# Routing tokens to experts in three waves of tiles, with lists of block numbers

**Profiler page.** How to read it: one execution, slowest core, us unless ns; L and a number is a source line. 1 busy time by engine, 2 the same in 40 slices (tenths; PEclk the granted TensorE clock), 3 DMA queues, 4 the chain that set the end, 5 groups by cost and what they waited for, 6 DMA issues and landing times.

```text
span 387.1 us, 5791 instructions
## 1 busy us (share of the span) xinstructions
PE 302.7 (78%) x1625; PEld 208.5 (54%) x1625; DVE 212.5 (55%) x800; ACT 135.6 (35%) x428; POOL 150.0 (39%) x242
## 2 busy tenths in 40 slices
PE   0899999979998879677169299968999999137860
PEld 0366676556863644344053256536888887035750
DVE  4355455334621746476135845544776555079996
ACT  1266767552010741654021000002555555115420
POOL 1339989760030004162400477750665555300000
PEclk9999999999998965578669799996999999758995
DMA  6969930000079200000100122224455541390014
GB/s 168 271 128 302 274 118 3 0 3 0 2 216 266 51 0 0 0 2 1 48 5 1 41 103 102 98 92 136 139 157 173 157 145 63 79 365 2 1 52 166
DMA packets 36074, 38.02 MB, mean 98 GB/s; under 512 B 5182, under 2 KB 31679, under 8 KB 36034
## 3 DMA queue, kind: packets, MB, share of 16 engines
q1 hardware_dynamic: 31650, 29.04, 26.5%
q0 software_dynamic: 3408, 8.43, 6.2%
q10 hardware_dynamic: 976, 0.08, 0.2%
HBM read 21.88 MB, written 16.57 MB: 99 GB/s over the span
## 4 chain that ended last, share of the span: by engine, by line
PE 20%; DVE 10%; POOL 9%; issue 6%; DMA 5%; SPq 0%; ACT 0%; POOLq 0%; DVEq 0%
PE psU L2458 9%; POOL XS L2346 4%; PE psY L2476 4%; POOL XS L2354 4%; DMA XY<-YS 3%; DVE GT L2750 2%; PE psG L2448 2%; DVE X L2766 2%; DVE Y L2779 2%; DVE X L2771 2%; DVE GT L2746 1%; PE psY L2468 1%; PE psG L2382 1%; PE psU L2382 1%; POOL YS L2362 1%
## 5 line engine op out<-in xcount | busy, mean ns | idle before, releaser
L2362 POOL DMA_INDIRECT YS<-XY,IB x39 | 38.4, 984 | 36.6 <-DVE IB L2713 20.3
L2458 PE MATMUL psU<-WGU,XT 128*128 x156 | 42.2, 395 | 0.0
L2565 ACT COPY XT<-psG 128x256 f32<-128x256 f32 x39 | 14.7, 378 | 58.4 <-PE psG L2448 58.4
L1190 POOL TENSOR_SCALAR UU<-UU,rs 128x257 f32<-128x257 f32 x32 | 29.8, 932 | 0.0
L2458 PEld LDWEIGHTS psU<-WGU,XT 128*128 128x128 f32 x156 | 28.0, 200 | 2.5 <-issue 0.2
L1355 ACT ACTIVATE UU<-UU,nm 128x129 f32<-128x129 f32 x64 | 28.4, 452 | 0.7 <-DVE nm L1464 0.7
L1464 DVE CUSTOM_DVE_ANT_0 UU<-psS,BI 128x129 f32<-128x129 f32 x64 | 19.1, 356 | 16.5 <-PE psS L1243 16.5
L2346 POOL DMA_INDIRECT XS<-AI,SI x16 | 15.7, 983 | 30.4 <-DVE SI L2671 25.8
L1189 POOL TENSOR_SCALAR UU<-UU,rs 128x129 f32<-128x129 f32 x32 | 19.6, 612 | 15.9 <-DVE rs L1474 15.7
L2476 PE MATMUL psY<-WD,HT 128*128 x78 | 23.4, 384 | 0.0
L2721 DVE TENSOR_SCALAR LK<-psU 128x128 f32<-128x128 f32 x39 | 11.4, 291 | 21.5 <-PE psU L2458 21.5
(11 more groups left out here) (318 smaller groups left out, 701.6 us busy)
## 6 DMA issues: line engine op xcount, KB each, us to landing
XS<-PZ SPq DMA_DIRECT2D x1, 5011.5 KB, 21.2
XY<-XS SPq DMA_DIRECT2D x39, 128.5 KB, 2.3
YR<-YS SPq DMA_DIRECT2D x2, 1028.0 KB, 6.9
BI<-in_bias SPq DMA_DIRECT2D x4, 512.0 KB, 8.9
X<-in_x SPq DMA_DIRECT2D x2, 768.0 KB, 11.2
out_dram<-X SPq DMA_DIRECT2D x3, 512.0 KB, 3.0
WGU<-YS SPq DMA_DIRECT2D x1, 1028.0 KB, 10.3
XY<-YS SPq DMA_DIRECT2D x1, 1028.0 KB, 12.4
```

The costliest lines, as they stand in the source:

```text
L1190: pool.tensor_scalar(U[:, he, W1:WU], U[:, he, W1:WU], rs[:, d, 2 * he + 1:2 * he + 2], None, ALU.mult).then_inc(n_done, 1)
L2362: pool.indirect_dma_start(YS[:, :], bass.IndirectOffsetOnAxis(ap=IB[:, b, n:n + 1], axis=0), YB[i][:, n, :], None, bounds_check=2 * NTOK - ...
L2458: mm = pe.matmul(psU[b % 2][:, n * D:(n + 1) * D], XT[b % 2][:, k, n * P:(n + 1) * P], WGU[:, k, bass.ds(which[b], 1), :].rearrange("p a m ...
```

**Timings so far.**

| | us |
|---|---|
| median of 3 runs (lowest to highest) | 387.33 (384.84 to 390.05) |
| the profiled execution's own time | 388.88 |
| its span, first to last instruction | 387.1 |
| TensorE busy in the span (matmuls) | 302.7 (78%) |
| VectorE busy | 212.5 (55%) |
| ScalarE busy | 135.6 (35%) |
| GpSimd busy | 150.0 (39%) |
| TensorE busy, 238 to 260 us | 19.68 of 22 |
| TensorE busy, 260 to 266 us | 3.34 of 6, granted clock 0.66 |
| TensorE busy, 290 to 326 us | 36.00 of 36, granted clock 1.00 |

**Task.**

```python
scores = softmax(logits)                       # 2048 x 8
topk_w, topk_idx = top_k(scores, 2)
topk_w = topk_w / (topk_w.sum(-1) + 1e-20)
gp = leaky(x @ w_gate[e]); up = x @ w_up[e]    # 256 -> 128, for each expert e
y_all[e] = (gp * up) @ w_down[e]               # 128 -> 256
y = (y_all[topk_idx] * topk_w).sum(1)
y = y + leaky(x @ sw_gate) * (x @ sw_up) @ sw_down     # shared, 256 -> 256 -> 256
```

**Change tried.** Tiles are scattered in three waves: tiles 0 to 7, 8 to 11 and 12 to 15, both choices of each. READY says how many blocks a wave is sure to complete: 9, 17, and all 39 at the end. For each wave VectorE makes a list of the experts (EBI) and of the first slots (STI) of its blocks, the whole blocks first. The first list is made before the shared network's first HH, the others after its third and fifth job. TensorE makes two more counts. SyncE reads each block's slot from STI and loads from there. TensorE reads 17 expert numbers in the shared network and the other 22 in its expert loop. The results' transfers count on two semaphores of three buffers each instead of one for each buffer.

```diff
+TRIO = 3
+WAVES = [8, 12, 16]
+READY = [-(-(2 * t * P - E * (P - 1)) // P) for t in WAVES[:-1]] + [NBK]
...
                 def _(sp):
...
-                    for g in range(2):
-                        sp.wait_ge(s_g0[g], 16 * TB)
-                    sp.wait_ge(s_g1, 16 * NT)
-                    xv = XS.rearrange("(b s p) d -> b p s d", s=SUB, p=P)
                     for b in range(NBK):
+                        if b in (0, READY[0], READY[1]):
+                            w = (0, READY[0], READY[1]).index(b)
+                            sp.wait_ge(s_route, TABLE[w])
+                            for c in ((0, 1), (2,), (3,))[w]:
+                                sp.wait_ge(s_first[c], 16 * TT)
+                            sp.wait_ge(s_second[w], 16 * (WAVES[w] - (WAVES[w - 1] if w else 0)))
                         if b >= RING:
                             sp.wait_ge(bt_done, b - RING + 1)
                             sp.wait_ge(s_ib, b - RING + 1)
-                        sp.dma_start(XB[b % RING][:, :, :], xv[b]).then_inc(s_xb[b % RING], 16)
+                        row = sp.value_load(STI[0:1, b:b + 1], min_val=0, max_val=(NBK - 1) * P)
+                        sp.dma_start(XB[b % RING][:, 0, :], XS[bass.ds(row, P), :]).then_inc(s_xb[b % RING], 16)
...
                 def _(pool):
...
+                    first_choice(0)
+                    first_choice(1)
+                    second_choice(0, 0)
+                    second_choice(1, 1)
+                    first_choice(2)
+                    first_choice(3)
+                    second_choice(2, 2)
+                    second_choice(3, 3)
...
                 def _(pe):
...
+                    for w in range(2):
+                        pe.matmul(count_first[w], TOT[0:WAVES[w] * E, :], same[0:WAVES[w] * E, :], start=True, stop=True)
                     pe.matmul(count_e, TOT[:, :], same[:, :], start=True, stop=True).then_inc(s_pe, 1)
...
                             n = len(which)
+                            if n in READY[:2]:
+                                pe.wait_ge(s_route, TABLE[READY.index(n) + 1])
                             which.append(pe.value_load(EBI[0:1, n:n + 1], min_val=0, max_val=E - 1))
...
                     for n in range(NJ):
                         if n >= 1 and n + 1 < NJ:
                             gate_up(n + 1)
                         if n == 1:
-                            pe.wait_ge(s_route, EXPERT_IDS)
-                        read_experts(6 * n)
+                            pe.wait_ge(s_route, TABLE[0])
+                        read_experts(min(5 * n, READY[0]) if n < 4 else READY[1])
                         down(n)
-                    read_experts(NBK)
...
                     for i in range(NBK + 3):
+                        read_experts(max(READY[1], i + 5))
                         if i < NBK:
                             turned(i)
...
                 def _(dve):
...
+                    chain(dve.tensor_scalar(early_n[:, :, :], counts_first, -float(P - 1), None, ALU.add), True)
...
-                    chain(dve.tensor_tensor(nbk[:, :], nbk[:, :], bof[:, :], ALU.add), True)
-                    chain(dve.tensor_tensor(EBC[:, :, :], nbk[0:1, :].unsqueeze(1).broadcast_to([1, NBK, E]),
-                                            blk_f[:, :].unsqueeze(2).broadcast_to([1, NBK, E]), ALU.is_le), True)
-                    chain(dve.tensor_reduce(EBF[:, :], EBC[:, :, :], AX_X, ALU.add), True)
-                    dve.tensor_scalar(EBI[:, :], EBF[:, :], float(E - 1), None, ALU.min).then_inc(s_route, 1)
+                    for w in range(2):
+                        chain(dve.tensor_tensor(CMP[0:1, :, :], early_n[:, w, :].unsqueeze(2).broadcast_to([1, E, NT]),
+                                                fill_f[0:1, :].unsqueeze(1).broadcast_to([1, E, NT]), ALU.is_gt), True)
+                        chain(dve.tensor_reduce(whole[:, w, :], CMP[0:1, :, :], AX_X, ALU.add), True)
+                    chain(dve.tensor_copy(whole[:, 2, :], nbk[0:1, :]))
+                    chain(dve.memset(given[:, :], 0.0), True)
+
+                    def table(w):
+                        lo = READY[w - 1] if w else 0
+                        m = READY[w] - lo
+                        new = slice(lo, lo + m)
+                        chain(dve.tensor_tensor(waiting[:, :], whole[:, w, :], given[:, :], ALU.subtract), True)
+                        chain(dve.tensor_tensor(BEF[0:1, :, :], tri[0:1, :, :], waiting[:, :].unsqueeze(1).broadcast_to([1, E, E]),
+                                                ALU.mult), True)
+                        chain(dve.tensor_reduce(ahead[:, :], BEF[0:1, :, :], AX_X, ALU.add), True)
+                        chain(dve.tensor_tensor(shift[:, :], bof[0:1, :], ahead[:, :], ALU.subtract))
+                        chain(dve.tensor_tensor(step[:, :], ahead[:, :], waiting[:, :], ALU.add), True)
+                        chain(dve.tensor_tensor(shift[:, :], shift[:, :], given[:, :], ALU.add))
+                        chain(dve.tensor_tensor(EBC[:, 0:m, :], step[:, :].unsqueeze(1).broadcast_to([1, m, E]),
+                                                blk_f[:, 0:m].unsqueeze(2).broadcast_to([1, m, E]), ALU.is_le), True)
+                        chain(dve.tensor_reduce(EBF[:, 0:m], EBC[:, 0:m, :], AX_X, ALU.add))
+                        chain(dve.tensor_tensor(step[:, 0:E - 1], shift[:, 1:E], shift[:, 0:E - 1], ALU.subtract), True)
+                        chain(dve.tensor_scalar(EBI[:, new], EBF[:, 0:m], float(E - 1), None, ALU.min))
+                        chain(dve.tensor_tensor(EBC[:, 0:m, 0:E - 1], EBC[:, 0:m, 0:E - 1],
+                                                step[:, 0:E - 1].unsqueeze(1).broadcast_to([1, m, E - 1]), ALU.mult), True)
+                        chain(dve.tensor_reduce(STF[:, 0:m], EBC[:, 0:m, 0:E - 1], AX_X, ALU.add), True)
+                        chain(dve.scalar_tensor_tensor(out=STF[:, 0:m], in0=STF[:, 0:m], scalar=shift[:, 0:1], in1=blk_f[:, 0:m],
+                                                       op0=ALU.add, op1=ALU.add), True)
+                        dve.tensor_scalar(STI[:, new], STF[:, 0:m], float(P), None, ALU.mult).then_inc(s_route, 1)
+                        if w < 2:
+                            chain(dve.tensor_scalar(ahead[:, :], ahead[:, :], -1.0, float(m), ALU.mult, ALU.add), True)
+                            chain(dve.scalar_tensor_tensor(out=ahead[:, :], in0=ahead[:, :], scalar=0.0, in1=waiting[:, :],
+                                                           op0=ALU.max, op1=ALU.min), True)
+                            chain(dve.tensor_tensor(given[:, :], given[:, :], ahead[:, :], ALU.add), True)
+
+                    table(0)
...
+                        if n in (2, 4):
+                            table(n // 2)
```

More of the change, by code:

```diff
@@ L2146, in program @@
             W2 = tensor(s3, "W2", [P, 2, NT])
-            s_ys = [sem(s3, f"s_ys{i}") for i in range(RING)]
+            s_ys = [sem(s3, f"s_ys{i}") for i in range(RING // TRIO)]
             Y = tensor(s3, "Y", [P, NT, D])
@@ L2192, in program @@
                 EBI = tensor(st, "EBI", [1, NBK], I32)
+                STF = tensor(st, "STF", [1, NBK])
+                STI = tensor(st, "STI", [1, NBK], I32)
+                early_n = tensor(st, "early_n", [1, 2, E])
+                whole = tensor(st, "whole", [1, 3, E])
+                waiting = tensor(st, "waiting", [1, E])
+                given = tensor(st, "given", [1, E])
+                ahead = tensor(st, "ahead", [1, E])
+                shift = tensor(st, "shift", [1, E])
+                step = tensor(st, "step", [1, E])
                 XY = tensor(st, "XY", [P, 2 * RING, D + 1])
@@ L2230, in program @@
                 s_route = sem(st, "s_route")
-                GUIDES, READ, SHIFTED, MARKED, TOTALS, SLOTTED, SLOT_IDS, EXPERT_IDS = range(1, 9)
+                GUIDES, READ, SHIFTED, MARKED, TOTALS, SLOTTED, SLOT_IDS = range(1, 8)
+                TABLE = (8, 9, 10)
                 s_ex = sem(st, "s_ex")
-                s_g0 = [sem(st, f"s_g0{g}") for g in range(2)]
+                s_first = [sem(st, f"s_first{c}") for c in range(NC_)]
                 s_i1 = sem(st, "s_i1")
-                s_g1 = sem(st, "s_g1")
+                s_second = [sem(st, f"s_second{w}") for w in range(len(WAVES))]
                 gu_done = sem(st, "gu_done")
@@ L2277, in program @@
                 count_e = bank(2, 0)[:, 2 * P:2 * P + E]
+                count_first = [bank(2, 0)[:, 2 * P + E * (w + 1):2 * P + E * (w + 2)] for w in range(2)]
+                counts_first = bank(2, 0)[0:1, 2 * P + E:2 * P + 3 * E].rearrange("p (w e) -> p w e", e=E)
                 def result(b):
@@ L2289, in larger, with trio, whole_trio @@
                     return psY[t // TB][:, 0, t % TB:t % TB + 1]
-                def used(i, b):
-                    return 16 * SUB * (b // RING + 1)
+                def trio(b):
+                    return b // TRIO % (RING // TRIO)
```

(31 more changed lines are left out.)

**Predicted.** From the first block the prediction took TensorE's chain as the bound, one block in 1.63 us, 39 times. Later start 0.5, clock -2.1 and reads 0.3 summed to -1.3 us: 386.0 us, range 381.5 to 391.5.

**After the run.** Run time went up by 1.1%.

| | before | changed |
|---|---|---|
| median (lowest to highest), us | 387.31 (382.56 to 390.99), 33 runs | 389.86 (387.75 to 393.48), 33 runs |
| span of the profiled execution, us | 387.1 | 392.1 |
| TensorE busy in the span, us | 302.7 | 305.6 |
| VectorE busy in the span, us | 212.5 | 220.4 |

The ratio is 1.0114, with a 95% interval of 1.0089 to 1.0139: slower, by less than 2%. The ratio leaves out executions that lie more than 1.5% above the fastest of their own kernel, which cuts more from the widely spread times of the kernel before; the plain medians differ by 2.55 us, the means of all 33 by 3.30 us.

The account below looks back on a forecast made before the run.

Parts of the forecast that it names:

- the rows' early arrival: Ahead of the expert blocks: rows some 15 us earlier gain little; at most 3.1 us of TensorE's idle time can go.
- The pause ahead of the blocks: TensorE's idle time before the first expert block: claimed to shrink from 4.4 to about 1.4 us.
- The gain by the clock in the first blocks: Start of the expert loop: the clock stays up after the shorter pause, so first blocks cost about 2.1 us less.
- six reads per job of the shared network showed no gap, so I put 0.3 us: Expert loop: TensorE's 22 reads of expert numbers give back 0 to 4 us, put at 0.3 us.
- moves back by: Ahead of the first HH: nineteen more small operations delay the whole shared network by 3.6 us, two extra counts included.
- the start of the blocks: Begin of the expert blocks: 259.5 + 3.6 = 263.1 us, 0.5 us later than before.
- the strongest other way: Expert loop: each read stops TensorE's queue about 0.4 us, 22 are 9 us, kernel 395 us; slower by over 2%: 0.12.

**Why the prediction was wrong.**

The forecast was 386.0 us, 1.3 us faster, no change that counts. The time, 389.86 us, lies in the range of 381.5 to 391.5 us and within 2%, but on the other side: the change made the kernel slower by 2.55 us by medians (ratio 1.0114, 1.0089 to 1.0139). The trace, counted from VectorE's copy of the logits, shows 2.8 us more.

**The main cause.** The change makes rows ready early (the first block's load was issued 35.9 us after the copy of the logits instead of 54.4) and then moves the work that comes ahead of the blocks back, so that the rows wait. VectorE's counts of whole blocks and the first list stand before the shared network's first hidden tile. They and two more counts of TensorE put it 4.0 us later, and after the longer pause of TensorE (10.34 us instead of 7.05) the clock stayed at its lower level for longer, which cost another 1.1 us: the expert loop began 2.1 us later than before, though its rows had long been there. On top of that, the 22 expert numbers read inside the loop cost 3.25 us; with no read in it the loop took 60.39 us instead of 63.65. Two gains stood against these 8.4 us: 3.1 us of wait for rows ahead of the loop, and 2.4 us by a loop that begins at the full clock. With the first list made after the second hidden tile, TensorE's first reads one job later to suit it, and nothing else changed, TensorE reached the loop 5.6 us earlier and the stretch from the copy of the logits to the end fell from 183.88 to 178.34 us, below the 181.04 us of the kernel before. By medians it was 386.70 us, against 387.71 us for the kernel before, measured beside it.

**What was right.** The prediction said that the rows' early arrival gains little, because the shared network and the last copy of Y hold the loop. Letting the first block in only after all 32 scatters cost the changed kernel just 0.4 to 0.9 us, and it kept the short pause and the full clock at the begin of the loop: those gains come from the later end of the shared network, not from the waves. With the first list made later the same gate cost 6.1 us (184.40 us instead of 178.34): the waves have a worth, which the list made first had eaten. The pause ahead of the blocks was put at 1.4 us and was 1.36. The gain by the clock in the first blocks was put at 2.1 us and measured 2.4.

**The step that failed: "six reads per job of the shared network showed no gap, so I put 0.3 us".** The term is the price of the 22 reads inside the expert loop, for which the prediction allowed 0 to 4 us. It measured 3.25 us in the changed kernel's trace, 2.2 us in its second, and 2.3 to 3.2 us in the three other traces with reads in the loop. With all reads taken out of the loop it took 60.39 us instead of 63.65. The absence of a gap was no price: there, a job of the shared network held 5.16 us of matmuls beside its six reads, more than six reads take. Where that cover was too short the price showed: with all reads moved into the shared network, 3.89 us passed between the last two products with SD, six reads between them, at most 0.65 us a read, and TensorE stood still for 1.92 us of it. The matmuls behind those reads use none of the numbers read, and still they waited. In the loop, with one read for each block, 0.10 to 0.15 us of each comes through. Why any of it shows there, with 1.63 us of matmuls beside each read, stays open. That the rest is hidden behind queued matmuls is my reading; no run here measured the queue. The Trainium skill ("DMA: Bandwidth & Descriptors", Latency and other measured facts) puts the floor of a `tensor_load` at about 600 ns; the bound of 0.65 us agrees with it, if these reads are such loads, which no run here shows. The Trainium skill ("Advanced Engine Details and Errata", Sequencer and Instruction Queues) also says that other engine instructions can be read and queued while a control instruction executes; the pause of 1.92 us behind six reads does not bear that out for matmuls behind reads.

**The second: the shared network "moves back by" 3.6 us.** The operations came to 4.02 us: VectorE's alone 3.3 us, the two counts of TensorE 0.7 us. What was missing altogether is the clock after the longer pause. The four matmuls of the next gate, right behind that pause's first product, took 2.87 us, where they took 1.88 us before, and the network came to its end 5.15 us later, not 3.6. In all four traces with a pause of 10.3 to 10.4 us they took 2.87 to 3.16 us, in all four with 5.8 to 7.1 us 1.88 or 1.89 us. Whether the length of the pause decides it, or the moment at which it ends, is not shown. So the start of the blocks, put 0.5 us later, was 2.1 us later.

In sum: 0.5 - 2.1 + 0.3 = -1.3 us was forecast, and 2.1 - 2.4 + 3.25 = +2.9 us happened.

**What stays open.** The prediction's price for the strongest other way, 0.4 us a read, was too high for the loop, but its direction was the one that came. Moving the reads back into the shared network did not help: the loop lost its 3.2 us and the network took 3.5 us more, in two pauses, one of them behind a wait for the list of the third wave. Whether reads spread over more jobs, with the third list earlier, would be free was not tried. And by medians the kernel with the later list was 1.0 us below the kernel before, where its trace has 2.7 us less from the copy of the logits on. The part ahead of that copy moved by 1.4 us among seven traces with the change's code, and stood 0.8 to 2.2 us later in them than in the one trace of the kernel before; whether some of that is the change's doing, and eats a part of the gain, is not shown.

**What to carry to other kernels.**

Data that come earlier are worth only what the next wait in line leaves; here the bookkeeping that made them early was put in front of that very wait, and moving it behind two tiles of other work turned a loss of 2.8 us into a gain of 2.7 us in the trace (by medians, a loss of 2.6 us into a gain of 1.0). Put small dependent operations where their engine waits anyway, not between an engine that has stood still for 7 us and the tile it waits for: here the longer pause was paid for twice, by itself and by the clock after it. And count a register read on a saturated engine as time: six among 5.16 us of matmuls showed nothing, but one in each 1.63 us of the expert loop cost 0.10 to 0.15 us, and six behind too little work cost 1.92 us together. No gap in one place is no price for another.

**What the runs showed of the hardware.**

- A register read by TensorE took at most 0.65 us (six in 3.89 us, with eight matmuls among them). With one read for each block in the expert loop, the loop grew by 0.10 to 0.15 us for each (2.2 to 3.25 us for 22).
- After a pause of 1.4 us TensorE's granted clock was 1.00, at its full level; after 4.4 us (the kernel before) and 6.9 us (the first list later, and the first block let in only after all 32 scatters) the first matmuls ran at 0.50, its lower level. Windows: columns are the stretch, its length, the busy time of PE, weight loads, VectorE, ScalarE and GpSimd (instructions), the granted clock, the share of DMA and GB/s. First the kernel before, whose pause ended at 262.61 us, then the one with the 6.9 us, whose pause ended at 265.65 us.

```profile
264.00:266.00 2.00, 2.00 (x7) 1.53 (x7) 0.07 (x1) 0.37 (x1) 0.00 (x0) 0.50 0.71 203
```

```profile
266.00:269.00 3.00, 2.66 (x9) 1.89 (x8) 0.65 (x4) 0.74 (x2) 0.00 (x0) 0.50 0.41 108
```

- The changed kernel, whose short pause ended at 266.86 us:

```profile
266.00:269.00 3.00, 1.81 (x10) 1.45 (x11) 1.34 (x6) 0.65 (x2) 0.00 (x0) 1.00 0.01 3
```

- Two small products with 8 columns, which read only the first 64 and 96 rows, moved the step of VectorE that waits for the counts by 0.73 us (8.08 to 8.81 us after the copy of the logits), 0.36 us each. A product with all 128 rows and 128 columns just ahead of them took 0.22 us to the begin of the next (214.88 to 215.10 us).
